# Perceiver block on eight cores: contiguous load runs, fp32r spread of the maxima, and half of the maxima subtracted by VectorE

### What does this kernel compute?

```python
def perceiver(x, ctx, ...):                       # x 8x64x256, ctx 8x1601x256, all fp32
    # cross attention, 16 heads of 16
    q = heads(layernorm(x) @ Wq + bq); k = heads(ctx @ Wk + bk); v = heads(ctx @ Wv + bv)
    x = x + merge(softmax(q @ k.T / 4) @ v) @ Wo + bo
    # self attention of the 64 tokens, 16 heads on 4 key heads: global (latent k, v) and local
    h = layernorm(x); a = h
    a = a + attn(rmsnorm(a) * norm1_w, g_wq, g_kv_down @ g_k_up, g_kv_down @ g_v_up) @ g_wo
    a = a + attn(rmsnorm(a) * norm2_w, l_wq, l_wk, l_wv) @ l_wo       # rope, qk norm, causal
    x = x + a
    # experts: the one of 8 with the largest router probability
    h = layernorm(x); p = softmax(h @ router_w.T + router_b); e = argmax(p)
    return x + (h @ expert_w[e].T + expert_b[e]) * max(p)
```

### What does the change do?

The host lays the weights and the context out so that each partition's data for one load is one run; x (twice) and the bias bo come inside the constant table. x and the constants thus come in one load of 204 KB where two of 64 and 71.5 KB were. Each chunk of the context is contiguous in its row, and wk and wv have tiles of their own. The fp32 matmuls of `spread_max` become fp32r. ScalarE splits chunk 1 ahead of the second key projection. `combine_up` moves from the end of the projections into the steps and uses both halves of the partitions; `project_out(0)` moves behind the last step, and five of six fillers there go; three are added at the start and three behind `turn_x`. In the second group VectorE subtracts the maximum into SBUF (`shift`), the matmul with `less` is gone, and three score buffers rotate.

```diff
-    order += V(11, 12) + [("UP",), ("MB", 0)]
+    order += V(11, 12) + [("MB", 0)]
-        order += [("S", s)] + (late[s] if s < len(late) else [])
+        order += [("S", s)] + (late[s] if s < len(late) else [("UP",)] if s == 5 else [])
-SC = 2
+SH = 2
+def slot(s):
+    return s % 2 if s < NP else (1, 0, 2)[(s - NP) % 3]
...
-            sp.dma_start(x_in[0:NQ, :], io["x"]).then_inc(x_loaded, 16)
             sp.dma_start(const[:, 0:C_FIRST], io["table"][:, 0:C_FIRST]).then_inc(first_loaded, 16)
             load_context(0)
-            sp.dma_start(wkv[:, :, 0:D], io["wk"].rearrange(by_rows, p=P)).then_inc(wk_loaded, 16)
+            sp.dma_start(wk[:].rearrange("p c n -> p (c n)"), io["wk"]).then_inc(wk_loaded, 16)
...
-            keep_clock(13, what=warm)
+            keep_clock(16, what=warm)
...
                 for g in range(PAIRS):
                     ins = pe.matmul(mb_bank[c][:, g * P:(g + 1) * P], row_max[:, c, g:g + 1].to_broadcast([P, P]),
-                                    ident, start=True, stop=True)
+                                    ident_r[:], start=True, stop=True)
...
-                if s >= SC:
-                    pe.wait_ge(p_ready, s - SC + 1)
+                user = slot_user(s)
+                if user is None and s > 1:
+                    pe.wait_ge(up_ready, DC)
+                elif user is not None and user < NP:
+                    pe.wait_ge(p_ready, user + 1)
+                elif user is not None:
+                    pe.wait_ge(s_taken, user - NP + 1)
...
+                if c:
+                    ins.then_inc(s_full, 1)
+                    return
...
                     turn_x()
+                    keep_clock(3, what=warm)
...
-                    if s + SC < len(STEPS):
-                        score(s + SC)
+                    if s < NP:
+                        score(s + 2)
+                    if s >= NP - 1 and s + 3 < len(STEPS):
+                        score(s + 3)
                     if s == len(STEPS) - 3:
+                        pe.wait_ge(up_ready, DC)
                         project_bias()
-                        project_out(0)
...
+            project_out(0)
             pe.wait_ge(small_ready, 2)
-            keep_clock(6)
+            keep_clock(1)
             project_out(1)
...
                     if item == ("K", 1, 0):
-                        split_hi(1)
...
                 elif item[0] == "QP":
                     keep_q()
+                    split_hi(1)
...
-                    act.wait_ge(s_full, s + 1)
+                    if c == 0:
+                        act.wait_ge(s_full, s + 1)
...
+                    else:
+                        act.wait_ge(s_taken, s - NP + 1)
+                        src = shifted[s % SH][0:r, :, 0:n]
...
+            def shift(s):
+                c, p = STEPS[s]
+                r, n = rows(2 * p), min(2, NT - 2 * p)
+                dve.wait_ge(s_full, s + 1)
+                if s >= NP + SH:
+                    dve.wait_ge(p_ready, s - SH + 1)
+                dve.tensor_tensor(shifted[s % SH][0:r, :, 0:n],
+                                  s_bank[0:r, slot(s) * 2:slot(s) * 2 + 2, 0:n * HALF * NQ].rearrange("p h (t i) -> p h t i", t=n),
+                                  max_all[0:r, c].bitcast(F32).rearrange("p (h i) -> p h i", h=2).unsqueeze(2).to_broadcast([r, 2, n, HALF * NQ]),
+                                  ALU.subtract).then_inc(s_taken, 1)
...
+                    if s >= NP:
+                        shift(s)
                     if s == NP:
                         sum_rows(0)
```

More of the change, by code:

```diff
@@ L51 @@
 C_BK = C_BQ + DC
-C_FIRST = C_BK + DC
+C_X = C_BK + DC
+C_FIRST = C_X + D
 C_ROPE = C_FIRST
@@ L61 @@
 C_RW = C_RB + E
-C_END = C_RW + DC * 2 * E
+C_BO = C_RW + DC * 2 * E
+C_END = C_BO + D
 def rope_table(base):
@@ L122, with slot_user @@
 M_HALVES = [(c, n, f) for _, c, n in M_GROUPS for f in range(2)] + [(1,) + i[1:] for i in ORDER if i[0] == "MH"]
-SC = 2
 PR = 3
+SH = 2
+def slot(s):
+    return s % 2 if s < NP else (1, 0, 2)[(s - NP) % 3]
+def slot_user(s):
+    return max([i for i in range(s) if slot(i) == slot(s)], default=None)
 HALF = HC // 2
@@ L138, in perceiver @@
         ident = const[:, C_IDENT:C_HEAD]
-        x_in, x_bo, bo_row = (sb(n, [P, D]) for n in ("x_in", "x_bo", "bo_row"))
+        x_in, bo_row = const[:, C_X:C_FIRST], const[:, C_BO:C_END]
+        x_bo = sb("x_bo", [P, D])
         xn = sb("xn", [NQ, D])
@@ L143, in perceiver @@
         wq = sb("wq", [P, DC, D])
-        wkv = sb("wkv", [P, DC, 2 * D])
+        wk, wv = (sb(n, [P, DC, D]) for n in ("wk", "wv"))
         w_hi, w_lo = (sb(n, [P, DC, 2 * D], F32R) for n in ("w_hi", "w_lo"))
         wo_pad = sb("wo_pad", [P, 4, DM])
-        bq_col, bk_col, bv_col = const[:, C_BQ:C_BK], const[:, C_BK:C_FIRST], const[:, C_BV:C_NORM]
-        raw = sb("raw", [P, DC, T])
+        bq_col, bk_col, bv_col = const[:, C_BQ:C_BK], const[:, C_BK:C_X], const[:, C_BV:C_NORM]
+        raw = sb("raw", [P, DC * T])
         ctx_hi, ctx_lo = (sb(n, [P, DC, TP], F32R) for n in ("ctx_hi", "ctx_lo"))
@@ L154, in perceiver @@
         qbd_hi, qbd_lo = (sb(n, [P, DC, HC, NQ], F32R) for n in ("qbd_hi", "qbd_lo"))
-        maxima, row_max = sb("maxima", [P, DC, PAIRS, NCH]), sb("row_max", [P, DC, PAIRS])
+        maxima, row_max = sb("maxima", [P, DC, PAIRS, NCH]), sb("row_max", [P, DC, PAIRS], F32R)
+        ident_r = sb("ident_r", [P, P], F32R)
         max_all = sb("max_all", [P, DC, HC * NQ], F32R)
@@ L158, in perceiver @@
         v = sb("v", [P, NT, H, VW])
+        shifted = [sb(f"shifted{i}", [P, 2, 2, HALF * NQ]) for i in range(SH)]
         probs = [sb(f"probs{i}", [P, 2, 2, HALF, NQ]) for i in range(PR)]
@@ L179, in perceiver @@
         x1 = sb("x1", [P, D])
-        free, taken = raw[:].rearrange("p c t -> p (c t)"), [0]
+        free, taken = raw, [0]
         def over_raw(r, n):
@@ L209, in perceiver @@
         k_bank, v_bank, m_bank = bank[0:2], bank[2:4], bank[4:8]
-        mb_bank, s_bank, o_ps, out_ps, comb_ps = bank[0:2], banks[:, 2:8], bank[0:2], bank[6], bank[1]
+        mb_bank, s_bank, o_ps, out_ps, comb_ps = bank[0:2], banks[:, 2:8], bank[0:2], bank[0], bank[6:8]
         xt_ps, q_ps = bank[4], bank[5]
-        x_loaded, x_twice, first_loaded, const_loaded, wq_loaded, wk_loaded, wv_loaded = (
-            sem(n) for n in ("x_loaded", "x_twice", "first_loaded", "const_loaded", "wq_loaded", "wk_loaded", "wv_loaded"))
+        first_loaded, const_loaded, wq_loaded, wk_loaded, wv_loaded = (
+            sem(n) for n in ("first_loaded", "const_loaded", "wq_loaded", "wk_loaded", "wv_loaded"))
         ctx_loaded = [sem(f"ctx_loaded{n}") for n in range(NCH)]
-        bo_loaded, wo_loaded = sem("bo_loaded"), sem("wo_loaded")
-        pads, v_ones, less_ready, ones_set, ones_ready, bias_ready, warm_ready = (
-            sem(n) for n in ("pads", "v_ones", "less_ready", "ones_set", "ones_ready", "bias_ready", "warm_ready"))
+        wo_loaded = sem("wo_loaded")
+        pads, v_ones, less_ready, ones_set, ones_ready, bias_ready, warm_ready, identr_ready = (
+            sem(n) for n in ("pads", "v_ones", "less_ready", "ones_set", "ones_ready", "bias_ready", "warm_ready", "identr_ready"))
         dve_step, act_step, pool_step = sem("dve_step"), sem("act_step"), sem("pool_step")
@@ L259, in perceiver, with raw_part @@
         att_ps, ot_ps, kt_ps = bank[1], bank[2][:, P:2 * P], bank[2][:, 2 * P:4 * P]
+        h_ps = bank[7]
         logits_ps, experts_ps, wgt_ps, fold_ps = bank[2], bank[4:8], bank[3], bank[1]
+        def raw_part(n):
+            at = slice(DC * EDGES[n], DC * EDGES[n] + DC * width(n, real=True))
+            return at, raw[:, at].rearrange("p (c t) -> p c t", c=DC)
         def max_banks(c, n, f):
@@ L287, in _ @@
             sp.dma_start(const[:, C_FIRST:C_END], io["table"][:, C_FIRST:C_END]).then_inc(const_loaded, 16)
[L288 to L294, removed]
+            sp.dma_start(wo_pad[:, :, 0:D], io["wo"].rearrange("p (j n) -> p j n", j=4)).then_inc(wo_loaded, 16)
+            sp.dma_start(down_up[:], io["g_down_up"]).then_inc(up_loaded, 16)
+            sp.dma_start(gq[:].rearrange("p c h n -> p (c h n)"), io["g_wq"]).then_inc(gq_loaded, 16)
             for i, name in enumerate(("g_wo", "l_wo")):
-                sp.dma_start(wo_lat[i][:, :, 0:D], io[name].rearrange("(f p) n -> p f n", p=P)).then_inc(wol_loaded, 16)
+                sp.dma_start(wo_lat[i][:, :, 0:D], io[name].rearrange("p (f n) -> p f n", f=2)).then_inc(wol_loaded, 16)
+            sp.dma_start(lqkv[:].rearrange("p c h n -> p (c h n)"), io["l_wqkv"]).then_inc(lqkv_loaded, 16)
             sp.dma_start(eb[:], io["expert_b"]).then_inc(router_loaded, 16)
-            sp.dma_start(ew[:], io["expert_w"].rearrange(by_rows, p=P)).then_inc(experts_loaded, 16)
+            sp.dma_start(ew[:].rearrange("p c n -> p (c n)"), io["expert_w"]).then_inc(experts_loaded, 16)
             sp.wait_ge(y_ready, 1)
@@ L322, in spread_queries @@
```

(57 more changed lines are left out.)

61 lines of the change are left out of this document (25 added, 36 removed).

### What does the profiler show before the change?

One profiled execution on the slowest core, in us unless ns is written; L12 is line 12 of the kernel. 1 busy time (PEld: TensorE's weight loads), 2 busy tenths in 40 slices (PEclk: granted clock), 3 DMA queues, 4 the chain that ended last, 5 costly groups with the idle time before them and its releaser, 6 DMA issues.

```text
span 100.4 us, 2486 instructions; the slowest of 8 cores (98.0 to 100.4 us)
## 1 busy us (share of the span) xinstructions
PE 90.1 (90%) x1051; PEld 62.8 (63%) x1051; DVE 42.1 (42%) x100; ACT 42.0 (42%) x93; POOL 36.3 (36%) x56
## 2 busy tenths in 40 slices
PE   5944958999999999989999999999998999899980
PEld 2313946786979887977777889864455354535520
DVE  0216132567739859304457430007361136125820
ACT  5110162282255376396752666540554145314210
POOL 3002008529991000898999992000030041003000
PEclk9995555569999999999999999999999999999999
DMA  1779998889971000000000000000000000000001
GB/s 25 89 206 300 251 297 198 154 181 340 357 248 69 0 0 0 0 7 0 10 0 7 3 7 0 7 0 7 0 0 0 0 3 0 7 0 0 0 0 26
DMA packets 4651, 7.02 MB, mean 70 GB/s; under 512 B 344, under 2 KB 4384, under 8 KB 4384
## 3 DMA queue, kind: packets, MB, share of 16 engines
q1 hardware_dynamic: 4640, 6.86, 25.3%
HBM read 6.80 MB, written 0.07 MB: 68 GB/s over the span
## 4 chain that ended last, share of the span: by engine, by line
PE 75%; DVE 8%; DMA 6%; ACT 4%; issue 2%; SPq 2%; DVEq 0%
PE banks L445 13%; PE banks L509 10%; PE banks L459 9%; PE banks L534 7%; DMA wkv<-wk_dram 6%; PE banks L407 5%; PE banks L473 5%; PE banks L683 4%; DVE maxima L898 3%; PE banks L519 3%; PE banks L486 2%; PE banks L550 2%; PE banks L666 2%; PE banks L655 2%; PE banks L425 2%
## 5 line engine op out<-in xcount | busy, mean ns | idle before, releaser
L898 DVE TENSOR_REDUCE maxima<-banks 128x2 f32<-128x896 f32 (+2 forms) x16 | 15.3, 988 | 8.0 <-PE banks L473 8.0
L779 ACT ACTIVATE probs<-banks 128x1024 f32<-128x1024 f32 (+1 forms) x14 | 13.5, 962 | 7.4 <-PE banks L519 7.4
L314 POOL TENSOR_TENSOR ctx_lo<-raw,ctx_hi 128x448 fp32r<-128x448 f32 (+2 forms) x6 | 6.4, 1089 | 16.3 <-ACT ctx_hi L717 16.3
L407 PE MATMUL banks<-ident_b 128*128 128x512 bf16 x43 | 12.2, 381 | 0.0
L445 PE MATMUL banks<-ctx_hi,w_hi 128*128 128x448 f32 (+2 forms) x16 | 6.0, 467 | 4.4 <-DVE w_hi L867 3.0
L732 ACT ACTIVATE k_hi<-banks,const 128x448 fp32r<-128x448 f32 (+2 forms) x8 | 4.8, 596 | 12.3 <-PE banks L445 12.3
L885 DVE SCALAR_TENSOR_TENSOR k_lo<-banks,const,k_hi 128x448 fp32r<-128x448 f32 (+2 forms) x8 | 5.1, 634 | 9.2 <-ACT k_hi L732 9.2
L534 PE MATMUL banks<-probs,v 128*17 128x64 f32 (+1 forms) x416 | 8.3, 220 | 0.3 <-ACT probs L779 0.3
L459 PE MATMUL banks<-w_hi,ctx_hi 128*128 128x256 f32 (+1 forms) x26 | 8.1, 310 | 0.0
L534 PEld LDWEIGHTS banks<-probs,v 128*17 128x17 f32 (+1 forms) x416 | 6.1, 97 | 2.6 <-issue 1.7
L459 PE MATMUL banks<-w_lo,ctx_hi 128*128 128x256 f32 (+1 forms) x26 | 7.5, 288 | 0.0
(11 more groups left out here) (173 smaller groups left out, 167.8 us busy)
## 6 DMA issues: line engine op xcount, KB each, us to landing
ew<-expert_w_dram SPq DMA_DIRECT2D x1, 2048.0 KB, 12.5
raw<-ctx_t_dram SPq DMA_DIRECT2D x2, 448.0 KB, 9.4
wo_pad<-wo_dram SPq DMA_DIRECT2D x1, 512.0 KB, 13.1
raw<-ctx_t_dram SPq DMA_DIRECT2D x1, 449.0 KB, 10.6
lqkv<-l_wqkv_dram SPq DMA_DIRECT2D x1, 384.0 KB, 13.4
raw<-ctx_t_dram SPq DMA_DIRECT2D x1, 256.0 KB, 5.2
wkv<-wk_dram SPq DMA_DIRECT2D x1, 256.0 KB, 6.0
wq<-wq_dram SPq DMA_DIRECT2D x1, 256.0 KB, 6.8
```

What stands on the lines that cost most here:

```text
L314: pool.tensor_tensor(ctx_lo[:, e, c], raw[:, e, c], ctx_hi[:, e, c].bitcast(F32), ALU.subtract).then_inc((lo0_ready, lo1_ready)[e], 1)
L407: pe.matmul(idle, what[:], what[:].unsqueeze(1).to_broadcast([P, 4, P]), start=True, stop=True)
L779: act.activation(probs[s % PR][0:r, :, 0:n].rearrange("p h t i q -> p h t (i q)"), s_bank[0:r, s % SC * 2:s % SC * 2 + 2, 0:n * HALF * NQ] ...
L898: dve.tensor_reduce(maxima[:, c, 2 * f:2 * f + 2, n], max_banks(c, n, f)[:, :, 0:width(n, real=True)], AX.X, ALU.max).then_inc(m_taken, 1)
```

### How fast was the old version?

| | before |
|---|---|
| three timed runs | 102.28 us median, 101.55 to 109.18 |
| profiled execution | 102.14 us, span of the slowest core (core 7) 100.4 us |
| spans of the cores | 98.0 to 100.4 us, mean granted clock 0.930 to 0.965 |
| busy on core 7 | PE 90.1, DVE 42.1, ACT 42.0, POOL 36.3 us |
| DMA | 4651 packets, 7.02 MB; 4384 of them under 2 KB |
| one exponential (ACT L779, 128x1024), 52 to 72 us | 1026 ns mean |
| one maximum (DVE L898, 128x898), 52 to 72 us | 1095 ns |

### What was expected?

TensorE was taken to set the order nearly everywhere before 70 us. Terms -3.5 -1.2 -1.5 -1.0 +0.4 = -6.8 us, 0.8 taken back for new waits, gave 96.3 us, 93.3 to 99.3 in 8 of 10 cases.

### Did it help?

Run time went down by 5.2%.

| | before | after |
|---|---|---|
| median of the timed runs | 102.38 us | 96.81 us (96.49 to 97.07) |
| ratio to before, 95% interval | | 0.948 (0.941 to 0.955) |
| profiled execution, span of its slowest core | 102.14, 100.4 us | 96.83, 95.0 us |
| spans of the cores | 98.0 to 100.4 us | 94.0 to 95.0 us |
| mean granted clock of the cores | 0.930 to 0.965 | 0.982 to 1.000 |

A forecast was written before the change was run, and what follows sets the result against it.

The forecast's parts named there:

- Load stage: TensorE's first projections: held clock and earlier chunk 1 split save 6 to 7 us, 3.5 us counted on the slowest core.
- one issue fewer and longer runs: Load stage: with these ahead of it, wk lands only about 1 us sooner, though the first loads grow by 69 KB.
- The spread: Eight fp32 passes taking 1.16 us go to fp32r: estimated half, 0.6 us saved, twice.
- the combination: Its move into the steps was put at a cost of 0.4 us.
- the moved projection: The first projection out (1.02 us) moves into the wait that six fillers (1.40 us) covered: 1.0 us saved.
- The second group: Subtraction leaves TensorE, 1.5 us over seven steps; VectorE's shift (1.2 us) and the exponential (1.03) fit under TensorE's 1.47.
- new waits: At the seam: 0.8 us taken back from the summed gain.
- The way to the other side: Scores, shift, exponential in series, 2.3 us a step, costing 4 us, clock drops as before: 102.5 us; slower by over 2%: 0.02.

### Why was the prediction right, and where two of its steps missed?

The prediction was 96.3 us, with a range of 93.3 to 99.3; the kernel takes 96.81 us against 102.38 before. The direction and the range held. But two steps missed by 1.5 to 2 us each, in opposite directions, and the sum came out close for that reason: that it lies within 0.5 us is luck.

**The main cause: TensorE's load stage, done at full clock and started sooner.** With the load stage put back (x in a load of its own, the old layout of weights and context, no added warm matmuls, the late split of chunk 1) and the rest of the change kept, the kernel took 101.29 us, 0.992 of the time before, where the full change reached 0.948. Before, TensorE on core 7 had no work from about 6 us until the split of wk was ready at 9.0; the granted clock was then 0.50 (the 1.2 GHz level) until about 21 us, and twelve projections took 5.01 us that take 2.46 at 1.00 (2.4 GHz). After the change the granted clock stays at 1.00 through this stage, on all cores of the profiled run.

**How much of it is the clock.** About 3 of the 5 us. The kernel before with warm matmuls alone has a core whose clock held through the whole stage and whose wk was split at the same time as on the slowest core before (8.39 and 8.40 us). It reached the maximum of the first group's rows at 36.75 us, where that core before took 39.85: 3.1 us for the clock on the slowest core. On the others before, with wk split at 8.2 to 8.4 us, it came at 38.7 to 39.7, so the clock was worth 2 to 3 us by core. The changed kernel's core 7 reached it at 34.81, another 1.9 us sooner at the same clock, with wk split 1.3 us sooner and chunk 1 split ahead of the second projection.

**What holds the clock is three parts together.** Undone one at a time, the added warm matmuls were worth 0.9 to 1.4% of the time, the early split of chunk 1 1.4%, and the constants and x in one load 1.2%; the matmuls alone on the old kernel gave 2.3%. The first and the third shorten the gap in TensorE's work ahead of the first projection, the second the gap ahead of chunk 1. Where a gap is left, some cores fall and others don't. Without the added warm matmuls the three cores that had idled 0.98 to 1.23 us ahead of the first projection fell to 0.50, and the five with at most 0.75 us did not. With x in its own load the four with 1.58 to 2.16 us fell, and the four with at most 0.96 us did not. With chunk 1 split late all eight waited 1.4 us ahead of it, and three fell. With warm matmuls alone on the old kernel all eight had that wait too, and three fell; but most of what that kernel lacks against the full change is the late start just named, not the second fall. Its slowest core had the first maximum at 37.31 us, only 0.6 later than the core whose clock held.

**The warm matmuls have a price.** In the changed kernel x is turned behind sixteen of them. On core 0 that was at 7.46 us, on core 1 at 6.67; wk's split started at 6.79 and 6.85 us, but core 0 reached the first maximum at 34.79 us and core 1 at 34.12. On cores 0, 5 and 7, the last three to reach it, the chain of waits goes through these matmuls and not through wk.

**Load stage, 3.5 us counted: too small.** I had 6 to 7 us to win on a core and took 3.5, for fear that some core would still drop; the slowest core is what counts. The first group's maximum came at 34.8 instead of 39.85 us on core 7, so the term is 5.0 us, and in the profiled execution no core dropped in this stage. wk landed 1.3 us sooner where 1 was forecast. The first loads grew by 64 KB (199.5 where 64 and 71.5 were), not by the 69 of the forecast.

**Why wk lands sooner: half of that reason failed.** I named one issue fewer and longer runs. With x in its own load again, wk was issued at 2.44 instead of 1.62 us on the slowest core and the kernel took 98.18 us, 0.960 of the time before. With all weights and the context in the old layout and the one load kept, it took 96.88 us, 0.953 of the time before, and wk's split began at 6.2 to 7.1 us, not later than the 6.8 to 7.3 of the changed kernel. The longer runs, which the title puts first, brought nothing that could be measured. The weights had come in pieces of 1 KB before (256 fp32 columns). The Trainium skill, "DMA: Bandwidth & Descriptors", section "Specifications", gives 512 bytes as the smallest transfer at line rate; by that rule no gain was to be had from longer runs, and the kernel with the old layout agrees, with wk no later in pieces of 1 KB.

**The spread, the combination and the moved projection: right.** Eight fp32 passes of 1.16 us became four of 0.66 us, 0.5 us each time where 0.6 was forecast; from the first to the second maximum a core takes 13.05 instead of 13.55 us. The combination took 0.24 us of TensorE at its new place, against 0.4; its scaling on VectorE took another 0.61 us. The move of the first projection out was put at 1.0 us. With the subtraction left to TensorE, core 0 took 16.92 us from the second maximum to the turned rows behind the attention, against 18.41 before. Less 0.5 us for the spread and with the combination's 0.24 us added back, that leaves an estimated 1.2 us for this move and the third score buffer together.

**The second group: this step failed.** I counted 1.5 us for the subtraction that leaves TensorE, less 0.8 us for new waits, on the ground that VectorE's shift (1.2 us) and the exponential (1.03 us) both fit under TensorE's 1.47 us. The shift took 1.22 us, as said, but it isn't all that VectorE has in a step. The clearing (0.48 us), the sum over rows (0.30), two reciprocals (0.54 each) with their products (0.22 each) and the scaling of the combined weights (0.61) stand in the first steps. On core 0 successive shifts began 1.85 us apart, more than the 1.71 us of a whole step before the change:

```profile
53.06 1.22 DVE L936 TENSOR_TENSOR shifted<-banks,max_all 128x1024 f32<-128x1024 f32 x1
54.91 1.22 DVE L936 TENSOR_TENSOR shifted<-banks,max_all 128x1024 f32<-128x1024 f32 x1
56.76 4.23 DVE L936 TENSOR_TENSOR shifted<-banks,max_all 128x1024 f32<-128x1024 f32 x4
```

Ahead of them scaling, clearing, first shift and first exponential ran in series, and TensorE waited 1.64 us at their end; its waits for exponentials add up to 2.4 us on core 0, where 0.8 were counted. On the stretch from the second maximum to the turned rows, core 0 took 18.41 us before and 18.17 after: 0.2 us, where the prediction's terms for it (subtraction, spread, projection, combination, waits) add up to 1.9. With the subtraction back on TensorE and all else kept it took 16.92 us, and the kernel 95.23 us, 0.938 of the time before. So the subtraction on VectorE costs about 1.2 us instead of bringing 0.7, and it swallowed most of what the spread and the moved projection had brought there.

**Order does not mend it.** With VectorE's first shift put ahead of the scaling and the clearing the kernel took 0.947 of the time before, the same as without; the first shift came 1.3 us sooner, the second only 0.15 us, as what was put off then stood ahead of it. The engine is full: on core 0 of the changed kernel it was busy 1.97 of 2 us in each of three windows in a row from 52 us, while TensorE had 0.39 us of work in the first of them.

The size of the shift was known beforehand to within 2%: the Trainium skill, "VectorE: DVE Perf Modes", section "The TRN2 errata", gives (N + 151) / 0.96 ns for an fp32 addition of two tensors. By that rule 1024 elements are an estimated 1224 ns; the subtraction here, with one operand in PSUM, took 1218 on average. What was missing in my sum was the other work of that engine. All of it but the scaling stood in the same place in the trace of the kernel before, from 55.59 to 58.78 us on core 7; the scaling was brought there by the change itself.

**The way to the other side.** I feared that scores, shift and exponential would run in series in every step while the clock dropped as before, for 102.5 us. The first half of it came in a milder form, in series once at the start of the group and 1.85 us to a step behind it instead of 2.3; the clock in the load stage held.

What stays open: how the 1.2% of the separate load divide. On its slowest core wk was split 1.0 us later than on core 7 of the changed kernel and the first maximum came 2.2 us later, so the later start explains at most about half there. Why wk lands late on four cores of that kernel and not on the others, with the same issue, isn't shown. Nor is it whether the 0.5% of the old layout is more than noise.

### What carries over to other kernels?

Look at the granted clock in the load stage first: a gap of up to 3 us in TensorE's work ahead of its first real matmul, and the slow clock behind it, were about 3 of a loss of 5 us here, and such a gap is closed by several small steps together, an issue fewer ahead of the critical load, a conversion moved up, idle matmuls in what is left; each gap needs its own. Idle matmuls that outlast the load delay what stands behind them. Before moving work to an engine that looks idle, add up everything it has to do in the very step where the work lands, not its average: an engine at 42% of the span before held up the steps of the second group after this change. And where a change has many parts, undo them one by one and together: the part that names a change need not be what makes it fast.

### What did the runs show that was not expected?

- In the changed kernel TensorE waited 1.64 us for the first exponential of the second group, on every core; on core 3 alone the granted clock was then 0.66 on average from 55 to 60 us. That core took 19.02 us from the second maximum to the turned rows where others took 18.17: a new wait can be paid twice. With the subtraction back on TensorE these windows show no such fall on any core.

```profile
50.00:55.00 5.00, 3.36 (x86) 2.92 (x84) 4.76 (x10) 2.12 (x2) 4.81 (x7) 1.00 0.01 3
55.00:60.00 5.00, 5.00 (x124) 4.12 (x120) 4.15 (x6) 3.17 (x3) 0.28 (x1) 0.66 0.01 2
```

- The cores of one execution differ in when the clock falls, with the same program: before the change their mean clock went from 0.930 to 0.965, and with the added warm matmuls taken out three cores fell and five did not. A bridge, matmuls that only fill a gap, that works on one core's trace is not shown to work on the slowest.
- The same load of wk, issued at the same time, was ready between 6.8 and 7.3 us in the changed kernel, between 6.2 and 7.1 with shorter runs, and between 6.2 and 7.3 with the same runs and fewer warm matmuls: the spread between cores is as large as the effect that was looked for.
